# First load cut in two and reordered, ScalarE scales the second low-rank factor, last output chunk summed in two steps

### Which function is being tuned?

```python
# x: (128, 32, 512). Four layers, each x = x + ffn(cond(x)).
# layer 0: attention over 8 mixing matrices, from the batch's condition vector
h = gelu(cond @ W0 + b0)
h = gelu(h @ W1 + b1)
att = softmax(h @ W2 + b2)                       # (b, 8)
y = einsum('boi,bih->boh', einsum('bk,koi->boi', att, weight), x) + (att @ bias_k)[:, :, None]
# its ffn: a full weight plus 16 scaled low-rank updates
x = x + y @ W.T + bias + sum_e coeffs[e] * scales[e] * (y @ A[e].T) @ Bf[e].T
# layer 1: grouped conv1d plus a term c_weight @ cond and fside, then 4 gated low-rank experts, top 2
# layer 2: attention as in layer 0 (own weights), then full weight plus chosen low-rank adapter
# layer 3: grouped conv1d with context, then
x = x + gelu(z @ inter_w + inter_b) @ output_w + output_b   # 512 -> 2048 -> 512
```

### Which lines change?

The pack `first` keeps what attention needs (568 columns, 284 KB); the rest (240 columns, 120 KB) becomes `second`. Of the first low-rank pair, Bf and half of A (384 KB) come next as `merge0`, then the other half of A (`merge0b`, 128 KB), then `second`, then `merge1`. On TensorE attention's last product comes right behind the second hidden layer, the context product and `do_context` move behind low-rank products 0 and 1, and the placing of the attention stands before products 2 and 3. ScalarE scales the second Bf where VectorE did. VectorE does `bias_by_row` ahead of the first `add_low_rank`, and the context's steps later. For the last output chunk the sum over hidden chunks 0 to 13 gets bias and residual ahead of time; the last two hidden chunks are summed for each half of the columns in a bank of its own, and one addition per half finishes it.

```diff
 
 FIRST, FIRST_W = columns(
     ("condT", B), ("W0_0", P), ("W0_2", P), ("b0_0", 1), ("b0_2", 1), ("W1_0", P), ("W1_2", P), ("b1_0", 1),
-    ("b1_2", 1), ("W2_0", MK), ("W2_2", MK), ("b2", 2 * MK), ("in_tile", T), ("place", P),
-    ("coef", ER), ("scal", ER), ("cw", 2 * C), ("cw_group", 2 * G), ("cw_pick", QP), ("fside", G))
+    ("b1_2", 1), ("W2_0", MK), ("W2_2", MK), ("b2", 2 * MK), ("coef", ER), ("scal", ER))
+SECOND, SECOND_W = columns(
+    ("in_tile", T), ("place", P), ("cw", 2 * C), ("cw_group", 2 * G), ("cw_pick", QP), ("fside", G))
...
+        def last_ps(h):
+            return psum[:, PA + h, 0:HR]
+
...
             load("first", first[:])
-            load("merge0", merge[:, 0:MERGE["A0"].stop])
+            load("merge0", merge[:, 0:MERGE["A0"].start + 2 * P])
+            load("merge0b", merge[:, MERGE["A0"].start + 2 * P:MERGE["A0"].stop])
+            load("second", second[:])
             load("merge1", merge[:, MERGE["Bf1"].start:])
             load("mix_a", mix_a[:])
...
             def merge_rank(e, chunks):
                 pe.wait_ge(loaded[f"merge{e}"], 16)
-                pe.wait_ge(bf_scaled, e + 1)
+                pe.wait_ge(bf0_scaled if e == 0 else bf1_scaled, 1)
                 for q in chunks:
+                    if e == 0 and q == 2:
+                        pe.wait_ge(loaded["merge0b"], 16)
                     last = product(psum[:, PC + q, :], rank_in[e][:, tile(q)], rank_out[e], e == 0, e == ER - 1)
                     if e == ER - 1:
                         last.then_inc(merged, 1)
@@ -469,18 +478,19 @@
             keep_warm(WARM)
             pe.wait_ge(loaded["first"], 16)
             hidden_layer(0, lambda s: condT)
-            product(psum[0:2 * C, PB + 1, 0:B], first[:, FIRST["cw"]], condT).then_inc(ctx_made, 1)
             keep_warm(2)
             pe.wait_ge(h_gelu, 1)
             hidden_layer(1, lambda s: h0[:, s, :])
+            do_attention()
+            merge_rank(0, range(1))
+            pe.wait_ge(loaded["second"], 16)
+            product(psum[0:2 * C, PB + 1, 0:B], second[:, SECOND["cw"]], condT).then_inc(ctx_made, 1)
+            merge_rank(0, range(1, 2))
+            pe.wait_ge(att_ready, 1)
+            product(psum[:, PB, 0:T * 2 * MK], second[0:B, SECOND["place"]],
+                    att_tiles[:].rearrange("p t n k -> p (t n k)")).then_inc(att_placed, 1)
             do_context()
-            merge_rank(0, range(1))
-            do_attention()
-            merge_rank(0, range(1, 3))
-            pe.wait_ge(att_ready, 1)
-            product(psum[:, PB, 0:T * 2 * MK], first[0:B, FIRST["place"]],
-                    att_tiles[:].rearrange("p t n k -> p (t n k)")).then_inc(att_placed, 1)
-            merge_rank(0, range(3, S))
+            merge_rank(0, range(2, S))
             merge_rank(1, range(S))
             pe.wait_ge(bias_split, 1)
             pe.wait_ge(ctx_kept, 1)
...
-                                   f == FK - 1 and n == 2)
+                                   f == (FK - 3 if s == S - 1 else FK - 1) and n == 2)
+                return last
+
+            def do_last(h):
+
+                n = 0
+                for f in (FK - 2, FK - 1):
+                    w = {k: x[down_piece(GROUPS - 1) % SPLIT_SLOTS][:, f % FG, (S - 1) * P:] for k, x in piece.items()}
+                    for i, j in TERMS:
+                        last = product(last_ps(h), w[i], hid[j][:, f % HID_SLOTS, half(h)], n == 0, n == 5)
+                        n += 1
                 return last
 
...
-            for s in range(S):
+            for s in range(S - 1):
                 do_down(FK - 2, s)
                 do_down(FK - 1, s).then_inc(summed, 1)
+            for h in range(HALVES):
+                do_last(h).then_inc(summed, 1)
 
         @block.scalar
         def _(act):
...
+            act.wait_ge(loaded["merge1"], 16)
+            act.wait_ge(bf0_scaled, 1)
+            nc.scalar.mul(rank_out[1], rank_out[1], scale[:, 1:2]).then_inc(bf1_scaled, 1)
             w0_high(0)
             x_high(0)
             w0_high(1)
...
-            def scale_rank(e):
-                dve.wait_ge(loaded[f"merge{e}"], 16)
-                nc.vector.tensor_scalar(rank_out[e], rank_out[e], scale[:, e:e + 1], None, ALU.mult)\
-                    .then_inc(bf_scaled, 1)
-
...
 
-
-            dve.wait_ge(ctx_made, 1)
-            dve.wait_ge(filled, GROUPS_FILLED)
-            nc.vector.tensor_tensor(
-                ctx_group[0:2 * C], psum[0:2 * C, PB + 1, 0:B].unsqueeze(1).to_broadcast([2 * C, 2 * G, B]),
-                first[0:2 * C, FIRST["cw_group"]].unsqueeze(2).to_broadcast([2 * C, 2 * G, B]), ALU.mult)\
-                .then_inc(ctx_grouped, 1)
-            scale_rank(0)
+            dve.wait_ge(loaded["merge0"], 16)
+            nc.vector.tensor_scalar(rank_out[0], rank_out[0], scale[:, 0:1], None, ALU.mult).then_inc(bf0_scaled, 1)
             dve.wait_ge(att_done, 1)
             link(nc.vector.tensor_tensor(
                 att16[:], psum[0:B, PB, 0:2 * MK].rearrange("p (n k) -> p n k", n=2),
...
                                     ALU.subtract).then_inc(att_shifted, 1)
-            dve.wait_ge(ctx_done, 1)
+
+            dve.wait_ge(ctx_made, 1)
+            dve.wait_ge(loaded["second"], 16)
+            dve.wait_ge(filled, GROUPS_FILLED)
             nc.vector.tensor_tensor(
-                ctxb[:], psum[:, PB + 1, P:P + 2 * G * T].rearrange("p (l g q) -> p l g q", l=2, g=G),
-                fside.unsqueeze(1).unsqueeze(3).to_broadcast([P, 2, G, T]), ALU.add).then_inc(ctx_kept, 1)
-            scale_rank(1)
+                ctx_group[0:2 * C], psum[0:2 * C, PB + 1, 0:B].unsqueeze(1).to_broadcast([2 * C, 2 * G, B]),
+                second[0:2 * C, SECOND["cw_group"]].unsqueeze(2).to_broadcast([2 * C, 2 * G, B]), ALU.mult)\
+                .then_inc(ctx_grouped, 1)
...
+
+            dve.wait_ge(ctx_done, 1)
+            nc.vector.tensor_tensor(
+                ctxb[:], psum[:, PB + 1, P:P + 2 * G * T].rearrange("p (l g q) -> p l g q", l=2, g=G),
+                fside.unsqueeze(1).unsqueeze(3).to_broadcast([P, 2, G, T]), ALU.add).then_inc(ctx_kept, 1)
             dve.wait_ge(loaded["mix_a"], 16)
             dve.wait_ge(att_kept, 1)
             link(mixing_products(nc.vector, 0, mix_a[:, MIX_A["wk0"]]))
             link(nc.vector.tensor_reduce(agg[:], prod, AXX, ALU.add))
             mixing_matrix(nc.vector, 0).then_inc(mix_ready, 1)
             mixed_biases()
+            bias_by_row()
             add_low_rank(0)
-            bias_by_row()
...
-            def store_ready(s, part, batches):
-
-                nc.vector.scalar_tensor_tensor(out=by_group(rows[:, s, part]), in0=by_group(down_ps(s)[:, part]),
+            def store_ready(s):
+
+                dve.wait_ge(summed, s + 1)
+                nc.vector.scalar_tensor_tensor(out=by_group(rows[:, s]), in0=by_group(down_ps(s)),
                                                scalar=later[:, LATER["outb"]][:, s:s + 1],
-                                               in1=res[:, batches, :, s].rearrange("p b g c -> p (b g) c"),
+                                               in1=res[:, :, :, s].rearrange("p b g c -> p (b g) c"),
                                                op0=ALU.add, op1=ALU.add).then_inc(out_done, 1)
 
+
+            dve.wait_ge(down_done, FK - 2)
+            nc.vector.scalar_tensor_tensor(out=by_group(rows[:, S - 1]), in0=by_group(down_ps(S - 1)),
+                                           scalar=later[:, LATER["outb"]][:, S - 1:S],
+                                           in1=res[:, :, :, S - 1].rearrange("p b g c -> p (b g) c"),
+                                           op0=ALU.add, op1=ALU.add).then_inc(last_based, 1)
             for s in range(S - 1):
-                dve.wait_ge(summed, s + 1)
-                store_ready(s, slice(0, ROWS), slice(0, B))
-            dve.wait_ge(summed, S)
+                store_ready(s)
+            dve.wait_ge(last_based, 1)
             for h in range(HALVES):
-                store_ready(S - 1, half(h), slice(h * HB, (h + 1) * HB))
+                dve.wait_ge(summed, S + h)
+                nc.vector.tensor_tensor(rows[:, S - 1, half(h)], last_ps(h), rows[:, S - 1, half(h)], ALU.add)\
+                    .then_inc(out_done, 1)
```

More of the change, by code:

```diff
@@ L135, in program @@
         first = sb("first_pack", [P, FIRST_W])
+        second = sb("second_pack", [P, SECOND_W])
         mix_a = sb("mix_a_pack", [P, MIX_A_W])
@@ L178, in program @@
         chosen = sb("adapter_chosen", [R2, B])
-        loaded = {n: sem(f"{n}_loaded") for n in ("first", "mix_a", "mix_b", "merge0", "merge1", "xr0", "xr1",
+        loaded = {n: sem(f"{n}_loaded") for n in ("first", "second", "mix_a", "mix_b", "merge0", "merge0b", "merge1", "xr0", "xr1",
                                                   "x0", "x1", "later", "lora", "ids")}
@@ L201, in program @@
         gelu, hid_hi = sem("gelu"), sem("hid_hi")
```

(14 more changed lines are left out.)

### What did one profiled run look like?

How to read it: one execution, slowest core, us unless ns; L and a number is a source line. 1 busy time by engine, 2 the same in 40 slices (tenths; PEclk the granted TensorE clock), 3 DMA queues, 4 the chain that set the end, 5 groups by cost and what they waited for, 6 DMA issues and landing times.

```text
span 172.0 us, 3073 instructions; the slowest of 8 cores (168.8 to 172.0 us)
## 1 busy us (share of the span) xinstructions
PE 166.1 (97%) x1293; PEld 140.4 (82%) x1293; DVE 65.5 (38%) x143; ACT 66.9 (39%) x122; POOL 58.9 (34%) x60
## 2 busy tenths in 40 slices
PE   7999999999899999999999999999999999999991
PEld 7933699978689999799898888888888888888880
DVE  0435895625888693272342410111101111011142
ACT  3140275344366353163158364073550733203300
POOL 5000005999652000059707519065190550000000
PEclk9999999999999999999999999999999999999998
DMA  5999983300524200001660140702400000000024
GB/s 137 239 312 289 323 296 103 149 4 6 160 88 149 97 0 4 4 0 25 234 234 4 36 208 0 244 0 46 202 0 0 0 0 0 4 0 0 0 82 162
DMA packets 3965, 16.51 MB, mean 96 GB/s; under 512 B 496, under 2 KB 1008, under 8 KB 2800
## 3 DMA queue, kind: packets, MB, share of 16 engines
q1 hardware_dynamic: 3600, 15.93, 28.5%
q10 hardware_dynamic: 352, 0.40, 0.7%
HBM read 15.27 MB, written 1.05 MB: 95 GB/s over the span
## 4 chain that ended last, share of the span: by engine, by line
PE 94%; ACT 3%; DVE 1%; issue 0%; DVEq 0%; POOL 0%; POOLq 0%
PE psum L430 91%; PE psum L515 2%; PE psum L539 1%; ACT turned_hi L789 1%; ACT turned_hi L801 1%; ACT windows L760 1%; ACT merge_pack L776 1%; DVE residual L1051 0%; PE psum L573 0%; DVE rows L1142 0%; DVEq L100 0%; POOL ones L374 0%; POOL windows L376 0%; POOLq L1266 0%
## 5 line engine op out<-in xcount | busy, mean ns | idle before, releaser
L397 POOL TENSOR_TENSOR piece_lo<-piece_raw,piece_hi 128x512 fp32r<-128x512 f32 x36 | 45.8, 1305 | 55.4 <-ACT piece_hi L772 31.5
L1137 DVE TENSOR_TENSOR hidden_lo<-scratch,hidden_hi 128x512 fp32r<-128x512 f32 x16 | 12.4, 774 | 63.0 <-ACT hidden_hi L875 63.0
L870 ACT ACTIVATE scratch<-psum,later_pack 128x512 f32<-128x512 f32 x16 | 11.0, 689 | 43.7 <-PE psum L430 43.6
L430 PE MATMUL psum<-hidden_hi,piece_hi 128*128 128x512 f32 x64 | 24.9, 389 | 0.0
L430 PE MATMUL psum<-hidden_hi,piece_lo 128*128 128x512 f32 x64 | 24.9, 389 | 0.0
L430 PE MATMUL psum<-hidden_lo,piece_hi 128*128 128x512 f32 x64 | 24.9, 389 | 0.0
L430 PE MATMUL psum<-turned_hi,piece_hi 128*128 128x256 f32 (+1 forms) x112 | 23.3, 330 | 0.3 <-ACT turned_hi L801 0.3
L430 PE MATMUL psum<-turned_lo,piece_hi 128*128 128x256 f32 (+1 forms) x112 | 23.5, 332 | 0.0
L430 PE MATMUL psum<-turned_hi,piece_lo 128*128 128x256 f32 (+1 forms) x112 | 23.2, 329 | 0.0
L430 PEld LDWEIGHTS psum<-turned_lo,piece_hi 128*128 128x128 f32 x112 | 17.8, 190 | 2.7 <-issue 0.8
L430 PEld LDWEIGHTS psum<-turned_hi,piece_hi 128*128 128x128 f32 x112 | 17.9, 189 | 2.5 <-ACT turned_hi L801 0.5
(11 more groups left out here) (136 smaller groups left out, 208.5 us busy)
## 6 DMA issues: line engine op xcount, KB each, us to landing
piece_raw<-in_pieces SPq DMA_DIRECT2D x9, 1024.0 KB, 4.9
merge_pack<-in_merge SPq DMA_DIRECT2D x2, 512.0 KB, 7.1
rows<-in_xr SPq DMA_DIRECT2D x2, 512.0 KB, 10.6
piece_raw<-in_w SPq DMA_DIRECT2D x2, 512.0 KB, 11.6
residual<-in_x SPq DMA_DIRECT2D x2, 512.0 KB, 14.2
lora_pack<-in_lora SPq DMA_DIRECT2D x1, 512.0 KB, 18.0
out<-rows SPq DMA_DIRECT2D x2, 256.0 KB, 2.5
first_pack<-in_first SPq DMA_DIRECT2D x1, 404.0 KB, 4.4
```

Of the source, the lines that this page charges most:

```text
L397: last = nc.gpsimd.tensor_tensor(part["lo"], raw[:, n % RAW_SLOTS, q], part["hi"].bitcast(F32), ALU.subtract)
L430: return nc.tensor.matmul(dst, lhsT, rhs, start=start, stop=stop)
L870: nc.scalar.activation(hidden[:, f % 2], up_ps(f), ACT.Gelu_apprx_tanh, bias=later[:, LATER["interb"]][:, f:f + 1]).then_inc(gelu, 1)
L1137: nc.vector.tensor_tensor(hid["lo"][:, slot], hidden[:, f % 2], hid["hi"][:, slot].bitcast(F32), ALU.subtract).then_inc(hid_lo, 1)
```

### How fast was the old version?

| | |
|---|---|
| median of 3 runs | 174.25 us (174.04 to 174.54) |
| profiled execution | 173.82 us |
| its span, slowest core (7) | 172.0 us; all cores 168.8 to 172.0 |
| TensorE busy on that core | 166.1 us, 97% |
| VectorE, ScalarE, GpSimd busy | 65.5, 66.9, 58.9 us |
| TensorE's share of the chain that ended last | 94% |
| DMA | 16.51 MB; queues busy for the first sixth of the span |

### What did the forecast say?

TensorE, busy 97% of the span, was taken to bound the kernel. 174.25 us less 0.35 for the end and 0.25 for the start gave about 173.65; predicted 173.7 us, range 172.7 to 174.8.

### Faster or slower?

Run time went down by 0.91%.

| | before | changed |
|---|---|---|
| median of 5 executions | 174.25 us (173.87 to 174.87) | 172.49 us (172.33 to 176.21) |
| ratio, 95% interval | | 0.9909 [0.9883, 0.9934] |
| profiled execution, span of the slowest core | 172.0 us | 170.7 us |
| spans of the eight cores | 168.8 to 172.0 us | 169.5 to 170.7 us |

The kernel is 0.9% faster.

What follows compares the result with a forecast made beforehand.

Steps and rivals of the forecast that it cites:

- the clock's term: TensorE's clock in the start: cores 1 and 3 should stay high, but this hardly moves the maximum; nothing in the sum.
- The other bound: Core 5, after the start: a granted clock of 0.81 binds it, so curing low starts hardly moves the maximum.
- The end, 0.35 us: Behind the last product: 0.44 us less addition, 0.08 us more for half-width products; gain about 0.35 us on every core.
- The start's waits, 0.25 us: TensorE's start: 1.00 us factor wait goes, gelu wait of about 0.5 us comes; net gain 0.2 to 0.4 us.
- the earlier first load buys nothing: Start: the earlier first load gains nothing by itself, since the ten warming products end after it landed.
- the way to the slower side: New short waits keep more cores low until 14 us, row bias delays first split weights 0.7 us: 174.9 us; slower 0.20.

### Why the prediction missed

It forecast 173.7 us with a range from 172.7 us; measured were 172.49 us, 1.0% below before where 0.3% was forecast. Direction right, size and cause not.

**Main cause.** The metric is the slowest of eight cores, and before nearly every execution had, by spans and mean clocks, a core on which TensorE ran at its low clock until about 12 to 14 us, from the start or after a fall. Of the 26 executions of the kernel before whose core spans are known, 22 had a core that spans 171.4 us or more. Of the changed kernel's five, one had. Two things made such cores; the change removed the first and made the second rarer:

- *A late rise.* One narrow product (64 by 16) at the first hidden layer let some cores rise to 2.4 GHz only at 13.4 to 13.9 us instead of by 6.5 us. The change had moved it behind the first low-rank product. Put back alone into the changed kernel, with the small load kept, it brought late cores back (13.6 us on two of eight) and the time rose to 175.3 us. With it and the eight narrow products that use it moved in the kernel before and nothing else changed, late cores (by span and mean clock) went from 44 of 250 to 2 of 80. The changed kernel has none in 40.
- *A fall behind a wait.* The wait for the first low-rank factor (up to 1.26 us) dropped the granted clock from 1.0 to 0.50 on two of eight cores, from 8.8 to 12.2 us and from 8.1 to 11.6 us. The change loads that factor behind 668 KB where it stood behind 916 KB. With the changed kernel's loads alone put back in the old order, six of eight cores fell and stayed low until 17 to 19 us: 177.8 us. Cores that look like fallen ones were 35 of 250 before and are 5 of 40 in the changed kernel, but of the three executions that hold them only one is long (176.21 us), and in the profiled one the two falls came at 45 us. The length of the wait alone does not decide: a core with 1.25 us (only the end changed) and one with 1.78 us (only the narrow products moved) kept the high clock.

Moving the narrow products alone gave no gain (ratio 1.0028 [0.9978, 1.0078]), as more cores then fell behind the wait, and undoing either half of the change made the changed kernel slower: both were needed. The earlier factor alone in the kernel before was not run.

The Trainium skill, page "TensorE: Matmul & The Clock Gate", section "Part 1: The HAM clock gate", says that the engine's clock follows how busy it has lately been, and that the moment of the rise varies from run to run with the same kernel. The traces agree that it varies, and show it vary by more than the 500 ns either way that the page gives: on 16 profiled cores with the old start 13 rose at 3.9 to 6.5 us and three at 13.4 to 13.9 us.

**The failed step.** The prediction had seen the low cores, named cores 1 and 3 as cured, and then said that this "hardly moves the maximum", since core 7 was bound "by a start that was low throughout". It knew that the low cores differ from one execution to the next, but took the late rise itself as given, where it hung on one product that the change moves. So the clock's term, which it put at nothing, was the whole gain: the slowest core's span went from 172.0 to 170.7 us, while the fastest core's grew from 168.8 to 169.5 us. The other bound that it named, a granted clock of 0.81 from 16 to 32 us on cores 4 and 5, was in no profile taken afterwards: an event of one execution, not a floor.

**The end, 0.35 us: not there.** The prediction took 0.44 us off behind the last product and paid 0.08 us for twelve half products. That part is as forecast: with the new end alone a core that keeps its clock takes 145.0 us from the first split product to the issue of the last store, not 145.4 us. The step that failed is that this would reach the metric. The last stores land later, in 2.7 to 3.6 us on the changed kernel's cores, where five of eight cores had 2.1 to 2.5 us before and three 2.9 to 4.0 us. The new end alone has a ratio of 1.002 [0.9972, 1.0068], and the new start alone takes 172.5 us, the same as both. Why they land later was not isolated: the halves' stores run beside the one before, and the cores now end closer together.

**The start's waits, 0.25 us: balanced on a core that keeps its clock.** The wait for the factor, 0.5 to 1.3 us on six cores, went (0.45 us are left on one core), and 0.59 us for the gelu came, as forecast (0.5). Cores at the high clock began the first split product at 20.7 to 21.3 us before and at 20.3 to 21.3 us after. The prediction also said that the earlier first load buys nothing, since the warming products end after it landed. On core 5 of before they did not: TensorE waited 0.26 us for that load, and no core of the changed kernel does.

**A loss that was not in the sum, about 0.6 us.** The prediction gave VectorE's row bias ahead of the first weight addition as the way to the slower side, and looked for it in the split weights. It came out in another place, 20 us later: GpSimd's chain starts on the last split weight and runs 0.54 us later against TensorE. VectorE's comparison and mask product for the gates each end with one of its two additions, so the gates are 0.55 us later too, and TensorE waits 0.6 us for them on five of the eight cores and 1.15 us on one (on the other two the trace lacks the products just before the wait). It can cost the clock as well: on two of eight cores the granted clock fell to 0.50 behind this wait, from 45.6 us to 49.0 us on one of them, whose last product then started 1.0 us later than that of a core that kept the clock (166.63 against 165.67 us). With that order alone undone the wait is gone and no core of the profile falls there, and the one execution with no low core took 171.8 us instead of 172.4 us. The Trainium skill, page "SBUF — State Buffer", section "Who interferes with whom", says that a VectorE instruction with two inputs in SBUF contends with a GpSimd instruction that reads SBUF. The trace agrees: the comparison and the mask product end within 0.05 us of the end of the addition that ran under them.

So an execution without low cores lost about 0.9 us, some 0.6 us of it at the gates; the rest fits stores that land 0.5 to 1.4 us later, less the 0.4 us saved ahead of them. The kernel before had two executions without a low core, 171.29 and 171.66 us, and both are shorter than every one of the changed kernel. The change wins by making the rule what was the exception.

### What carries over to other kernels?

With several cores the time is the maximum over cores, so look at each core's start before summing one core's rows: where the same instruction takes twice as long on one core as on another, ask which narrow products or waits around the rise decide it, for that can be worth more than all the waits themselves. Move narrow products behind the point where the clock is up, and order the loads so that no wait follows soon after. And when an engine off the critical path is moved by 0.5 us, follow what it releases: here GpSimd's later additions held up VectorE's gates 20 us on.

### What did the runs show of the hardware that was not expected?

- The mean granted clock does not tell of a late rise: core 7 of the kernel before has 0.997, and two cores of the changed kernel with one narrow product more have 1.000, though each ran its first 13.5 us at 1.2 GHz. The records begin at the rise; only durations show it (1.22 us against 0.71 us for the same four instructions).
- Falls were seen behind shorter waits than the 1.17 us of the kernel before. With the new start and the old end, one core was granted 0.50 from 7.5 to 10.9 us behind 0.59 us for the gelu and some 0.2 us for the factor. With VectorE's row bias alone in its old place, one core fell behind the 0.59 us and nothing else, from 7.5 to 17.7 us (span 172.9 us, the other cores 168.3 to 170.0). Behind the wait for the gates two of eight cores of the changed kernel were granted 0.50 from 45.6 and 45.9 us to 49.0 and 49.3 us, while the core with the longest such wait, 1.15 us, kept the clock. The changed kernel's 176.21 us execution has a core of 174.4 us with a mean clock of 0.971, the mean of the fallen cores with the old loads. So the changed kernel still holds this risk.
- After a fall near 8 us the clock was back by 12 us in the kernel before. In the changed order of products one core was back at 10.9 us and one at 17.7 us, and with the loads in their old order the six that fell were back only at 17 to 19 us. What decides between them was not isolated.
